# FFN contraction laid out by tokens, last image's expansion kept in PSUM until its clip, first image's clip and gelu in three parts

## The edit

The contraction of the FFN takes the hidden activations as the stationary operand and the weights as the moving one, so its result lies by tokens; the bias enters as a first matmul over one row of ones. ScalarE's `b_y2` and TensorE's `yt` are gone, and the maximum and the clip read the contraction's PSUM bank. The last image's expansion isn't copied out: maximum and clip read its PSUM banks. The first image's clip and gelu are in three parts of 256, and the contraction waits for them block by block. WARM isn't edited, and its entry "yt.1": 13 stays with no piece to use it.

```diff
--- before.py
+++ after.py
@@ orders of the engines: only the pieces that no longer exist are gone @@
...
-a_pv0.2 a_pv1.2 a_osel.2 a_ont.2 a_x2t.1 a_proj.2 a_y1.1 a_x2t.2 a_y1.2 gam1.2 w2m.0 w2m.1 w2m.2 gam2.2 yt.0 yt.1 c_xt.0 c_q.0
-yt.2 c_conv.0 c_xt.1 c_tq.0 c_xt.2 c_q.1 c_tt.0 c_offs.0 c_conv.1 c_conv.2 c_tt.1 c_sel0.0 c_offs.1 c_tt.2 c_sel1.0 c_sel2.0
...
+a_pv0.2 a_pv1.2 a_osel.2 a_ont.2 a_x2t.1 a_proj.2 a_y1.1 a_x2t.2 a_y1.2 gam1.2 w2m.0 w2m.1 w2m.2 gam2.2 c_xt.0 c_q.0 c_conv.0
...
-a_exp1.1 a_x2c.0 bias_put.0 a_y1c.0 a_ot.1 a_oc.1 a_exp0.2 a_exp1.2 a_ot.2 a_oc.2 a_x2c.1 a_y1c.1 a_x2c.2 a_y1c.2 signs_2.0
-gelu_table.0 gelus.2 b_y2.0 b_y2.1 b_y2.2 c_xnt.0 c_xp.0 c_qh.0 c_qm.0 c_xnt.1 c_xp.1 c_qt.0 c_tg.0 c_qh.1 c_th.0 c_xnt.2 c_xp.2
...
+a_exp1.1 a_x2c.0 bias_put.0 a_y1c.0 a_ot.1 a_oc.1 a_exp0.2 a_exp1.2 a_ot.2 a_oc.2 a_x2c.1 a_y1c.1 a_x2c.2 signs_2.0 gelu_table.0
+gelus.2 c_xnt.0 c_xp.0 c_qh.0 c_qm.0 c_xnt.1 c_xp.1 c_qt.0 c_tg.0 c_qh.1 c_th.0 c_xnt.2 c_xp.2 c_qm.1 c_tg.1 c_hy0.0 c_hy1.0
...
@@ -145,7 +145,7 @@
-    ffn=(("w1", P, (HID,)), ("w2", P, (MT, C)), ("w1s", P, (HID,)), ("b2", P, (1,)), ("be2c", P, (PARTS,))),
+    ffn=(("w1", P, (HID,)), ("w2", P, (MT, C)), ("w1s", P, (HID,)), ("b2", 1, (C,)), ("be2c", P, (PARTS,))),
@@ -264,7 +264,7 @@
-        y2 = sb("y2", [P, 3, TOK])
+        y2 = sb("y2", [P, IMAGES, TILES * C])
@@ -307,7 +307,7 @@
-        counts = dict(b_dg=2, a_y1=2, ...
+        counts = dict(b_dg=2, b_cl=MT, b_h=MT, a_y1=2, ...
@@ -371,7 +371,7 @@
-        W2_BANK = (2, 0, 1)
+        W2_BANK = (3, 0, 1)
@@ -785,9 +785,11 @@
             def a_gm(i):
+                last = i == IMAGES - 1
                 for b in range(2):
-                    dve.wait_ge(*at("a_y1", i, b + 1))
-                    v.tensor_reduce(gm1[:, 2 * i + b:2 * i + b + 1], y1[:, i, y1_part(b)], AX.X, ALU.max, apply_absolute_value=True).then_inc(sem("a_gm"), 1)
+                    dve.wait_ge(*at("a_y1m" if last else "a_y1", i, b + 1))
+                    part = flat(0, MT * TOK)[:, y1_part(b)] if last else y1[:, i, y1_part(b)]
+                    v.tensor_reduce(gm1[:, 2 * i + b:2 * i + b + 1], part, AX.X, ALU.max, apply_absolute_value=True).then_inc(sem("a_gm"), 1)
             def largest(n, i, sig, found):
@@ -830,12 +832,15 @@
                 l = glim[:, 0]
                 w("b_lim", 0)
-                v.tensor_scalar(y1[:, i, :], y1[:, i, :], l[:, 1:2], l[:, 2:3], ALU.min, ALU.max).then_inc(sem("b_cl"), 1)
+                src = flat(0, MT * TOK) if i == IMAGES - 1 else y1[:, i, :]
+                step = MT * TOK if i else TOK
+                for n in range(0, MT * TOK, step):
+                    v.tensor_scalar(y1[:, i, n:n + step], src[:, n:n + step], l[:, 1:2], l[:, 2:3], ALU.min, ALU.max).then_inc(sem("b_cl"), step // TOK)
             def gm2(i):
-                dve.wait_ge(*at("b_y2", i))
-                v.tensor_reduce(gm2_[:, i:i + 1], y2[:, i, :], AX.X, ALU.max, apply_absolute_value=True).then_inc(sem("b_gm2"), 1)
+                dve.wait_ge(*at("b_w2", i))
+                v.tensor_reduce(gm2_[:, i:i + 1], ps[:, W2_BANK[i], 0:TILES * C], AX.X, ALU.max, apply_absolute_value=True).then_inc(sem("b_gm2"), 1)
             def gx2(i):
@@ -854,15 +859,15 @@
                 l = glim[:, 1]
                 w("b_lim", 1)
                 dve.wait_ge(*at("b_gm2", i))
-                v.tensor_scalar(y2[:, i, :], y2[:, i, :], l[:, 1:2], l[:, 2:3], ALU.min, ALU.max).then_inc(sem("b_cl2"), 1)
+                v.tensor_scalar(y2[:, i, :], ps[:, W2_BANK[i], 0:TILES * C], l[:, 1:2], l[:, 2:3], ALU.min, ALU.max).then_inc(sem("b_cl2"), 1)
             def x2(i):
-                dve.wait_ge(*at("b_yt", i))
+                dve.wait_ge(*at("b_cl2", i))
                 w("b_qs", 1)
                 dve.wait_ge(*at("a_x2n", i))
                 xi = x_all[:, i].rearrange("p t n -> p (t n)")
-                v.scalar_tensor_tensor(xi, ps[:, W2_BANK[i], 0:TILES * C], qs[:, 1:2], xi, ALU.mult, ALU.add).then_inc(sem("b_x2"), 1)
+                v.scalar_tensor_tensor(xi, y2[:, i, :], qs[:, 1:2], xi, ALU.mult, ALU.add).then_inc(sem("b_x2"), 1)
             def c_st(i):
@@ -1178,14 +1183,10 @@
                 w("b_qs", 0)
                 for u in range(i - GIMG + 1, i + 1):
-                    w("b_cl", u)
-                    a.activation(y1[:, u, :], y1[:, u, :], ACT.Gelu, scale=qs[:, 0:1]).then_inc(sem("b_h"), 1)
-
-            def b_y2(i):
-
-                act.wait_ge(*at("b_w2", i))
-                w("b_yt", i - 3)
-                a.activation(y2[:, i, :], ps[:, W2_BANK[i], 0:TOK], ACT.Identity, bias=b2[:, 0:1]).then_inc(sem("b_y2"), 1)
+                    step = MT * TOK if u else TOK
+                    for n in range(0, MT * TOK, step):
+                        w("b_cl", u, (n + step) // TOK)
+                        a.activation(y1[:, u, n:n + step], y1[:, u, n:n + step], ACT.Gelu, scale=qs[:, 0:1]).then_inc(sem("b_h"), step // TOK)
             def c_xnt(i):
@@ -1536,7 +1537,10 @@
                 for k in range(MT):
                     b = k * TOK // BANK
                     if k % 2 == 0:
-                        banks.take([b], "a_y1", i, b + 1)
+                        if i == IMAGES - 1:
+                            banks.take([b], "b_cl", i)
+                        else:
+                            banks.take([b], "a_y1", i, b + 1)
                     ins = mm(flat(0, MT * TOK)[:, cols(k, TOK)], w1s[:, cols(k)], turned["x2"][:, 0])
                     if k in (1, MT - 1):
                         ins.then_inc(sem("a_y1m"), 1)
@@ -1558,23 +1562,17 @@
             def w2m(i):
-                banks.take([W2_BANK[i]], "b_y2", i)
+                banks.take([W2_BANK[i]], "b_cl2", i)
                 warm(f"w2m.{i}", W2_BANK[i])
-                pe.wait_ge(*at("b_h", i))
                 if i == 0:
                     pe.wait_ge(sem("signs"), 2)
+                every = bass.AP(b2[:].tensor, b2[:].offset, [b2[:].ap[0], [0, TILES], b2[:].ap[1]])
+                mm(ps[:, W2_BANK[i], 0:TILES * C].rearrange("p (t n) -> p t n", t=TILES), onesm[0:1, :], every, True, False)
                 for k in range(MT):
-                    ins = mm(ps[:, W2_BANK[i], 0:TOK], w2s[:, k, :], y1[:, i, cols(k, TOK)], k == 0, k == MT - 1)
+                    pe.wait_ge(*at("b_h", i, k + 1))
+                    for t in range(TILES):
+                        ins = mm(ps[:, W2_BANK[i], cols(t, C)], y1[:, i, TOK * k + P * t:TOK * k + P * t + P], w2s[:, k, 0:C], False, t == TILES - 1 and k == MT - 1)
                 ins.then_inc(sem("b_w2"), 1)
-
-            def yt(i):
-
-                banks.take([W2_BANK[i]], "b_x2", i)
-                warm(f"yt.{i}", W2_BANK[i])
-                pe.wait_ge(*at("b_cl2", i))
-                for t in range(TILES):
-                    ins = m.transpose(ps[:, W2_BANK[i], cols(t, C)], y2[0:C, i, cols(t)], ident[0:C, 0:C])
-                ins.then_inc(sem("b_yt"), 1)
             def c_xt(i):
@@ -1949,7 +1947,7 @@
-    L["b2"] = rows(np.asarray(a["L0_ffn_b2"]).reshape(C, 1))
+    L["b2"] = np.ascontiguousarray(np.asarray(a["L0_ffn_b2"], f).reshape(1, C))
```

More of the change, by code:

```diff
@@ L89 @@
 a_tq.2 a_stt1.1 a_s0.2 a_x2t.0 bias_turn.0 a_s1.2 a_y1.0 a_pv0.1 a_pv1.1 a_nm.2 a_osel.1 a_stt0.2 a_ont.1 a_stt1.2 a_proj.1
-a_pv0.2 a_pv1.2 a_osel.2 a_ont.2 a_x2t.1 a_proj.2 a_y1.1 a_x2t.2 a_y1.2 gam1.2 w2m.0 w2m.1 w2m.2 gam2.2 yt.0 yt.1 c_xt.0 c_q.0
-yt.2 c_conv.0 c_xt.1 c_tq.0 c_xt.2 c_q.1 c_tt.0 c_offs.0 c_conv.1 c_conv.2 c_tt.1 c_sel0.0 c_offs.1 c_tt.2 c_sel1.0 c_sel2.0
-c_offs.2 c_sm.0 c_sel0.1 c_kv.0 c_sel1.1 c_sel2.1 c_tq.1 c_sel0.2 c_sm.1 c_sel1.2 c_tk.0 c_sel2.2 c_s0.0 c_s1.0 c_kv.1 c_q.2
@@ L93 @@
[L93 to L96, removed]
@@ L97 @@
-c_stt2.2 c_up1.1 c_stt3.2 c_pv0.2 c_stt4.2 c_stt5.2 c_dn3.0 c_pv1.2 c_pv2.2 c_dn4.0 c_osel.2 c_up2.1 c_dn5.0 c_ont.2 c_up3.1
-c_proj.2 c_up4.1 c_dn0.1 c_dn1.1 c_up5.1 c_x3t.2 c_dn2.1 c_gate.2 c_up0.2 c_dn3.1 c_dn4.1 c_dn5.1 c_up1.2 c_up2.2 c_dn0.2
-c_up3.2 c_dn1.2 c_dn2.2 c_up4.2 c_up5.2 c_dn3.2 c_dn4.2 c_dn5.2
+a_pv0.2 a_pv1.2 a_osel.2 a_ont.2 a_x2t.1 a_proj.2 a_y1.1 a_x2t.2 a_y1.2 gam1.2 w2m.0 w2m.1 w2m.2 gam2.2 c_xt.0 c_q.0 c_conv.0
+c_xt.1 c_tq.0 c_xt.2 c_q.1 c_tt.0 c_offs.0 c_conv.1 c_conv.2 c_tt.1 c_sel0.0 c_offs.1 c_tt.2 c_sel1.0 c_sel2.0 c_offs.2 c_sm.0
@@ new lines @@
+c_sel0.1 c_kv.0 c_sel1.1 c_sel2.1 c_tq.1 c_sel0.2 c_sm.1 c_sel1.2 c_tk.0 c_sel2.2 c_s0.0 c_s1.0 c_kv.1 c_q.2 c_s2.0 c_s3.0
+c_sm.2 c_s4.0 c_tk.1 c_s5.0 c_s0.1 c_s1.1 c_q2.0 c_stt0.0 c_stt1.0 c_stt2.0 c_tq.2 c_stt3.0 c_pv0.0 c_stt4.0 c_stt5.0 c_pv1.0
+c_s2.1 c_s3.1 c_pv2.0 c_s4.1 c_osel.0 c_s5.1 c_kv.2 c_ont.0 c_q2.1 c_proj.0 c_stt0.1 c_stt1.1 c_tk.2 c_stt2.1 c_stt3.1 c_x3t.0
+c_pv0.1 c_stt4.1 c_up0.0 c_stt5.1 c_pv1.1 c_s0.2 c_s1.2 c_pv2.1 c_up1.0 c_gate.0 c_s2.2 c_s3.2 c_up2.0 c_osel.1 c_up3.0 c_s4.2
@@ L100 @@
+c_ont.1 c_up4.0 c_proj.1 c_up5.0 c_s5.2 c_dn0.0 c_dn1.0 c_q2.2 c_x3t.1 c_dn2.0 c_stt0.2 c_stt1.2 c_gate.1 c_up0.1 c_stt2.2
```

(18 more changed lines are left out.)

## The computation

```python
def _quantize_activations_groupwise(x):          # QB = 128, EPS = 1e-5
    for g in range(NUM_GROUPS):                  # 5 groups of 3 images
        ag = x[g * gs:(g + 1) * gs]
        gamma = jnp.max(jnp.abs(ag))
        xq = xq.at[g * gs:(g + 1) * gs].set(jnp.clip(ag * QB / (gamma + EPS), -QB + EPS, QB - EPS))

def _bitlinear(x, W, b):
    y = jnp.einsum('btc,oc->bto', x, sign(W - mean of its group)) + b
    return _quantize_activations_groupwise(y)

h = _bitlinear(x, W1, b1)                        # 96 -> 384
h = jax.nn.gelu(h, approximate=False)
out = _bitlinear(h, W2, b2)                      # 384 -> 96
t = t + out                                      # t: tokens of the three images
# then: layer norm, query projection, grouped 3x3 convolution, offsets, sampling, ...
```

## Baseline

| | |
|---|---|
| time, median of 3 | 209.97 us (209.78 to 210.35) |
| time of the profiled execution | 208.68 us, span 206.9 us on its slowest core |
| spans of the 8 cores | 205.0 to 206.9 us |
| granted TensorE clock, mean by core | 0.964 to 0.982 |
| busy in the span | PE 176.4 us (85%), DVE 116.6 (56%), ACT 106.4 (51%), POOL 35.7 (17%) |
| chain that ended last | PE 62%, DVE 20%, ACT 7%, issue 5% |

### Profiler output for the unedited kernel

How to read it: one execution, slowest core, us unless ns; L and a number is a source line. 1 busy time by engine, 2 the same in 40 slices (tenths; PEclk the granted TensorE clock), 3 DMA queues, 4 the chain that set the end, 5 groups by cost and what they waited for, 6 DMA issues and landing times.

```text
span 206.9 us, 4692 instructions; the slowest of 8 cores (205.0 to 206.9 us)
## 1 busy us (share of the span) xinstructions
PE 176.4 (85%) x1888; PEld 120.4 (58%) x1888; DVE 116.6 (56%) x323; ACT 106.4 (51%) x181; POOL 35.7 (17%) x119
## 2 busy tenths in 40 slices
PE   8639978789968687888998997788679999999993
PEld 2315446557655373687975655333435785788883
DVE  4466897746354626551668859945824882144211
ACT  2135988456313660345063654677398548836330
POOL 4500300028011001450310000000010043060400
PEclk9856999999988999999999999999999999999999
DMA  6938500000000000000000000000000000000000
GB/s 109 269 115 130 209 2 0 6 0 3 3 5 0 0 0 3 2 0 3 0 0 3 0 3 0 0 3 0 0 3 2 0 5 0 3 19 0 22 0 19
DMA packets 3185, 4.87 MB, mean 24 GB/s; under 512 B 1230, under 2 KB 2524, under 8 KB 3164
## 3 DMA queue, kind: packets, MB, share of 16 engines
q1 hardware_dynamic: 2876, 4.31, 7.9%
q10 hardware_dynamic: 288, 0.27, 0.9%
HBM read 4.27 MB, written 0.31 MB: 22 GB/s over the span
## 4 chain that ended last, share of the span: by engine, by line
PE 62%; DVE 20%; ACT 7%; issue 5%; DMA 2%; POOL 2%; SPq 1%; DVEq 0%
PE ps L1329 51%; DVE nmax_c L928 6%; PE ps L1421 4%; PE ps L1343 3%; PE ps L1338 3%; DMA x_all<-in_x 2%; ACT prob L1277 2%; DVE wprod L919 2%; DVE stacks_t L960 1%; DVE nmax_a L751 1%; ACT stacks_t L1134 1%; POOL rstd_a L499 1%; ACT stacks_t L1139 1%; DVE stats_a L607 1%; DVE prob L722 1%
## 5 line engine op out<-in xcount | busy, mean ns | idle before, releaser
L928 DVE TENSOR_REDUCE nmax_c<-ps 128x4 f32<-128x1024 f32 x18 | 21.4, 1220 | 10.7 <-PE ps L1329 10.6
L1329 PE MATMUL ps<-stacks_t 64*64 64x64 bf16 (+1 forms) x432 | 17.4, 222 | 4.9 <-DVE nmax_c L928 1.5
L1277 ACT ACTIVATE prob<-ps 128x1024 f32<-128x1024 f32 x18 | 17.6, 1031 | 5.5 <-PE ps L1329 5.3
L1338 PE MATMUL ps<-onesb 128*128 128x512 bf16 x53 | 15.4, 423 | 4.9 <-DVE wsum L659 3.3
L1329 PE MATMUL ps<-turned_x,we 128*128 128x256 f32 x72 | 18.9, 390 | 0.0
L1329 PEld LDWEIGHTS ps<-stacks_t 64*64 64x64 bf16 (+1 forms) x432 | 8.1, 103 | 18.5 <-issue 8.6
L1329 PE MATMUL ps<-we,hidden 128*128 128x96 f32 x144 | 18.3, 278 | 0.0
L1329 PEld LDWEIGHTS ps<-we,hidden 128*128 128x128 f32 x144 | 17.1, 191 | 1.6 <-issue 1.5
L1421 PE MATMUL ps<-identb,stacks 128*128 128x128 bf16 x216 | 15.2, 221 | 2.5 <-ACT stacks_t L1134 1.3
L1307 ACT ACTIVATE hidden<-ps 128x512 f32<-128x512 f32 x18 | 10.8, 599 | 10.3 <-PE ps L1329 10.3
L1421 PEld LDWEIGHTS ps<-identb,stacks 128*128 128x128 bf16 x216 | 12.9, 99 | 5.4 <-issue 2.3
(11 more groups left out here) (248 smaller groups left out, 325.8 us busy)
## 6 DMA issues: line engine op xcount, KB each, us to landing
we<-in_we SPq DMA_DIRECT2D x1, 768.0 KB, 6.3
sample<-in_sample SPq DMA_DIRECT2D x1, 672.0 KB, 7.9
we<-in_we SPq DMA_DIRECT2D x1, 576.0 KB, 7.2
conv<-in_conv SPq DMA_DIRECT2D x1, 545.0 KB, 6.7
hidden<-in_ffn SPq DMA_DIRECT2D x1, 530.0 KB, 5.4
hy<-bt_scratch SPq DMA_DIRECT2D x8, 42.4 KB
x_all<-in_x SPq DMA_DIRECT2D x3, 96.0 KB, 4.6
out<-u_hid SPq DMA_DIRECT2D x3, 96.0 KB, 1.6
```

The source lines that it names most:

```text
L928: v.tensor_reduce(dst, src, AX.X, ALU.max, negate=True).then_inc(sem("c_mx"), 1)
L1277: a.activation(prob[:, k % 4, :], flat(4 + 2 * (k % 2), 1024), ACT.Exp, scale=float(HD) ** -0.5).then_inc(sem("c_exp"), 1)
L1329: return m.matmul(o, l, r, start=start, stop=stop)
L1338: m.matmul(ps[:, bank, :].rearrange("p (r n) -> p r n", n=P), onesb[:], every, start=True, stop=True)
```

## Measured

Slower: a run takes 1.6% more time than it did.

The changed kernel takes 213.44 us (median of 4, 213.03 to 213.85) against 210.16 us for the kernel before (209.78 to 210.6): ratio 1.0156, 95% interval 1.0119 to 1.0192. Forecast were 211.1 us and a range from 209.2 to 212.8. The profiled execution has spans of 207.7 to 211.2 us and a mean granted clock of 0.941 to 0.967 by core, where it was 0.964 to 0.982.

The account below looks back on a forecast made before the run. The slack-free chain of waits from 66 to 86 us was taken to bound the kernel: -0.6 - 0.5 - 0.25 - 0.15 + 0.8 + 0.1 gives 0.6 us earlier, against 1.8 for the clock, net 1.2 slower: 211.1 us, range 209.2 to 212.8.

Parts of the forecast that it names:

- The direction and the fall of the clock: TensorE idle about 79 to 83 us without its thirteen warming matmuls, so the clock drops; slower by over 0.3%, chance 0.67.
- how long the clock stays low: First image's turns, query product and convolution, all on the path, run at low clock: 1.8 us lost in all.
- the short matmuls: First image's turns and query product ahead of its convolution, slowed by the low clock: about 0.6 us lost.
- the part of the convolution that passes before the clock is back: First image's convolution, slowed until the granted clock returns: about 1.2 us lost.
- the chain of values was to be 0.6 us shorter: Waits between VectorE, ScalarE and TensorE from 66 to 86 us, without slack: first image's residual 0.6 us earlier.
- last image's copy out of PSUM gone: Copy ahead of the first maximum, 0.59 us, taken out of the chain: about 0.6 us saved.
- first image's clip and gelu in three parts: Contraction starts after a gelu piece of 256, 0.48 us instead of 0.95; scale 0.3 later behind three clips: nets 0.15 saved.
- from the contraction's start to the second maximum: add gone, contraction longer: Bias add and copy ahead of second maximum gone, about 0.5 us saved; contraction of 42 instructions, not 18, 0.8 longer.
- filling behind the contraction, past the second diagonal: Six warming matmuls behind the contraction end a little past the second diagonal: about 0.1 us added.
- no transposes ahead of the residual: Transposes between second clip and residual gone; only 0.25 us saved, since the residual still waits for the second scale.
- the figure of 0.12 us per instruction: Rate for the contraction's 42 instructions, taken from the convolution's 36 of 96 columns in 4.23 us.

## Looking back

### Why the prediction failed, though it named the cause

**Main cause.** The clock of TensorE. The change takes away the two transposes per image behind the second clip, and 13 filling matmuls hung on one of them. TensorE then stands idle for 4.6 us, its granted clock falls from 1.00 (2.4 GHz) to 0.50 (1.2 GHz) on all eight cores, and the next large piece of work, the first image's convolution, takes up to 7.49 us instead of 4.23. From the turn to the end of the convolution this costs 2.95 us in the mean of the cores, of 3.28 us lost in all. Shown both ways: the kernel before without these 13 matmuls and otherwise untouched takes 213.26 us against 209.51; the changed kernel with 19 filling matmuls up to the next turn takes 209.87 us against 210.11. The Trainium skill, TensorE: Matmul & The Clock Gate, "What's actually happening", says that the throttled state is the default and that activity releases it; the traces here agree, at 0.50 behind idleness and at 1.00 where filling reaches up to the next work.

**The direction and the fall of the clock: right.** The prediction said that the uncalled piece takes its filling with it, that the clock would fall with the first image's turn, and that this would outweigh a shorter chain of values. The first two came true; there was no shorter chain to outweigh.

**The step that failed most: how long the clock stays low.** The prediction charged 1.8 us, 0.6 for the short matmuls and 1.2 for "the part of the convolution that passes before the clock is back". The short ones cost 0.45 us (turn to convolution 2.62 us instead of 2.17). The convolution cost 1.7 us on the best core and 3.3 on the worst, 2.5 in the mean of eight: it ran at half clock for 3.7 to 6.8 us, though TensorE worked throughout. The mean total is 2.95 us, and as the time is that of the slowest core, the worse cores count. As an estimate, 1.2 us lost stand for about 2.4 us at half clock (the worst core lost 3.3 us in 6.8), and no row gave that length. The trace of the kernel before had a longer one: at its start, on core 4, filling begins at 15.69 us and TensorE works on from there, but the clock, low since 9.2 us, is back only at 19.4, 3.7 us later:

```profile
8.00:10.00 2.00, 2.00 (x7) 1.27 (x8) 0.90 (x3) 0.94 (x3) 1.89 (x6) 0.80 1.02 301
18.00:20.00 2.00, 2.00 (x18) 1.52 (x16) 0.55 (x2) 0.37 (x1) 0.00 (x0) 0.64 1.07 151
```

(The number before the last two is the granted clock.) On the eight cores it is 3.6 to 5.9 us. Half of that, 1.8 to 3.0 us, would have been an estimate for the convolution alone.

**The second step that failed: the chain of values was to be 0.6 us shorter.** It is 0.21 us longer at the first image's residual. By its terms, forecast and measured:

| term | forecast | measured |
|---|---|---|
| last image's copy out of PSUM gone | -0.6 | -0.61 |
| first image's clip and gelu in three parts | -0.15 | -0.04 |
| from the contraction's start to the second maximum: add gone, contraction longer | -0.5 + 0.8 | +0.91 |
| filling behind the contraction, past the second diagonal | +0.1 | +0.06 |
| no transposes ahead of the residual | -0.25 | -0.11 |

The large miss is the contraction. In its new layout an image takes 12 matmul instructions of 96 columns behind 12 loads of 128, 1.51 us from their first start to the next bias, and the bias matmul over one row (two instructions) takes another 0.5 us, 2.03 in all for each of the later images. Before, 6 instructions of 256 columns took 1.3. The second image of the changed kernel on core 6, from its bias to the next:

```profile
74.26 0.59 PE L1330 MATMUL ps<-hidden,onesm 1*128 1x192 f32 x2
74.78 1.58 PE L1330 MATMUL ps<-w2s,y 128*128 128x96 f32 x12
76.29 0.59 PE L1330 MATMUL ps<-hidden,onesm 1*128 1x192 f32 x2
```

The block on the chain is 5.63 us instead of 4.17, 1.46 longer, where 0.8 was forecast; the figure of 0.12 us per instruction was nearly right for the 96-column ones (0.126) and far off for the bias (0.26). So turning the contraction to lie by tokens costs more on TensorE than the bias add, and the transposes it spares on the chain, bring. These sizes are read from the traces of the whole change; no kernel was run with the contraction's layout alone.

The three-part clip brings next to nothing (0.04 us), since the scale is computed behind all three parts: it comes 0.38 us later, against 0.43 that the first gelu piece is shorter (0.52 instead of 0.95).

**What the range missed.** The upper bound of 212.8 lay 1.7 us above the forecast. The low clock cost 1.15 us more than forecast (2.95 against 1.8), and the chain came out 0.75 worse at the turn (0.15 longer instead of 0.6 shorter), 1.9 us together. With both as measured, 210.16 + 0.15 + 2.95 gives 213.3, and 213.44 was measured.

**What of the change is good.** Only the expansion kept in PSUM. Alone it puts every step from the first maximum on 0.61 us earlier and shortens each core by 0.6 us from there to its end. In the time of the slowest core that was not to be told from nothing (ratio 0.9991, 0.9965 to 1.0016).

### What to carry to other kernels

Filling matmuls belong to a stretch of time and not to a piece of code: when a piece goes, read off the trace where TensorE will stand idle, and let the filling reach up to the next real work; 13 that ended 1.2 us too early lost 1.4%, 13 placed 0.9 us later 0.4%, 19 lost nothing. When a chip's time is that of its slowest core, look at the granted clock of all of them, since one kernel can keep it on four and lose it on four. When a forecast charges for a low clock, take its length from a stretch of the trace where the clock was low while TensorE worked. A matmul turned so that its many short columns follow as many full weight loads can cost more than the transposes that the turn saves: count its instructions, the bias among them, at the rate that rows of the same shape show.

### What the runs showed of the hardware that was not expected

- The clock fell behind idle stretches much shorter than 4.6 us: on all cores behind 2.74 us (six filling matmuls), and on four of eight, in the profiled execution, behind 1.24 us (thirteen), both followed by a few short matmuls with gaps of 0.55 and about 0.3 us between them. In both it fell only after work had resumed, 0.03 to 2.3 us behind the first short matmul; with thirteen begun later it fell on one core 0.8 us into the convolution. Whether the idle stretch or the sparse work behind it decides was not separated.
- It came back late under dense work: 3.7 to 6.8 us behind the start of a convolution that left TensorE no gap. At the start of the kernel before it is back 3.6 to 5.9 us, by core, behind the start of the filling at 14.3 to 16.3 us.
- A float32 clip of 768 columns takes 1.07 us out of PSUM and 0.66 to 0.68 out of SBUF. The Trainium skill, VectorE: DVE Perf Modes, "Why PSUM operands drop a tier", ties this to the single read port that PSUM offers VectorE, with float32 held to the plain rate; the two durations agree with that. Here it cost nothing, since ScalarE was still busy with the images before.
